# Gate products and ranks moved between other products of TensorE, and the attention's end worked by tiles and by halves of the tokens

## The chip, the cores and the metric

One core of one Trainium2 chip runs the whole program. The metric is the time of one execution on the device in microseconds (us). The engines are TensorE (PE; its weight loads are listed as PEld), VectorE (DVE), ScalarE (ACT), GpSimd (POOL) and SyncE (SP), which issues most DMA transfers.

## What is computed

A small language model's tower over 4 sequences of 512 tokens, width 256, all in float32: `h = embed(x)`, then four times `h = h + layer(layernorm(h))`:

- attention: short convolutions of q, k, v; a delta rule over time (`u_adj = u - w @ S; out = q @ S + attn @ u_adj; S = S + k.T @ u_adj`); two FIR filters; for each of the four branches (short, long, delta, direct) and each head the statistics mean, variance, mean absolute value and norm; a gate MLP on them; `o` = the branches mixed by the gate, RMS-normalised per head, times `o_w`
- product keys: `xn = v / |v| * gamma * sqrt(256)`, then scores, top-k, and two table products
- a state-space layer: `xz = x @ W_in + b_in`, a scan over time, `y = (C h + D x_proj) * silu(z)`, `y @ W_out`
- experts: two shared ones for all tokens, and 3 of 15 routed ones for each token by `top_k(softmax(x @ gW + gb))`

## The kernel before

The program handles one sequence (round) after the other, rounds 0 to 3; 512 tokens are 4 tiles of 128 partitions. Each round goes through attention, product keys ("peer"), state-space ("ssm") and experts ("moe"). After round 3 a routed stage works 38 tiles of 256 gathered rows through the 15 routed experts. In rounds 0 to 2 (`ahead` is true) the first part of the next sequence's attention (embedding, q, k, v, windows, filters, gram matrices) is woven into this round's peer, ssm and moe stages.

Each engine has its own instruction list, written out by hand, and executes it in order; semaphores in `S[...]` connect them. There is no planner: what stands behind a waiting instruction on its engine waits too. `v.step` counts an instruction of VectorE, `v.settle` waits until all counted ones are done, `v.link` does both.

What the change and the prediction touch:

- **Recurrence and statistics** (`attn_tensor`, `attn_scalar`, `attn_vector`). For tile t VectorE masks the attention (L1291), then adds to the state (L1299 or L1302); TensorE's next tile needs that state. ScalarE copies the delta output of the tile to `feats` (L1186, `do_ready`). `in_pause` puts filter taps and the statistics of the other three branches between the masks; in round 0 these reach into the tile loop, in rounds 1 to 3 they are finished before it. After tile 3 the delta branch's statistics run over all four tiles at once, five parts (L1239 to L1249), then `l2_ready` (L1311), the root, `stat_ready`. TensorE meanwhile issues products whose result nobody reads, `spare_products` (L946): 8 here.
- **The attention's end.** VectorE forms the mix of 4 tiles (L1346), adds the four branches (L1350 to L1353), squares, sums (L1356), waits for ScalarE's root (L1208), scales (L1360). TensorE fills with 15 spare products, then turns `o_tok` (L636), waits for ScalarE's two copies (L642), multiplies by `o_w` (L1106), and issues 5 more spare ones. VectorE adds the halves to `hid` (L1369) and normalises (`norm_vector`).
- **gamma** (`peer_vector`). One VectorE instruction multiplies the 128x1024 normalised rows by sqrt(256) and gamma (L1414) before TensorE turns them (L636) and ScalarE copies them out (L642, `turn_scalar`).
- **ssm_tensor**, rounds 0 to 2: projections 0 to 3, windows, the state input, four products with `w_C` (L1763), then four times a gate projection (L1736) and 16 of 64 filter products of the next sequence (`long_fir`, L775), then the output product (L1775). VectorE alternates four filter taps (L872) with one gating product (L1836) for each gate chunk.
- **moe_tensor**. `first(0)`: four chunks of the shared expert's first product (L1858), each followed by 8 of the filter products (rounds 0 to 2). Then, once VectorE has chosen the experts (`sel_ready`), the **ranks**: small products that count how many earlier tokens took each expert (L1881 to L1885), and the turned gates (L1890). VectorE makes slots of them (L1971 to L1981); GpSimd then scatters rows and marks with 24 indirect DMAs (L2015, L2020) and waits for all of them.
- **End of a round.** Every engine increments `iter_done` when it is through, GpSimd after its scatters have landed; SyncE stores `hid` (L2250), clears the semaphores (L2238) and releases all (L2239).

## Time and profile before

| | |
|---|---|
| median of 3 runs | 2475.14 us (2466.24 to 2479.53) |
| the profiled execution's own time | 2462.0 us |
| its span | 2460.2 us, mean granted clock of TensorE 0.882 |
| busy share of the span: PE, PEld, DVE, ACT, POOL | 81%, 59%, 70%, 23%, 17% |
| starts of the rounds' first VectorE mask (L1215) | 124.45, 636.87, 1145.51, 1657.37 us |
| first instruction of VectorE after round 3 (L2036) | 2143.44 us |

All positions below are us from the span's start. A row of the timeline gives start, length, engine, line, operation, output<-inputs, the count of instructions merged in it, and in brackets the idle time of the engine before it with what released it.
### The profile page before, as it was taken

How to read it: one execution, taken by the hardware profiler on the slowest of the kernel's cores; microseconds unless marked ns; L12 is line 12 of the kernel's file. 1: busy time of each engine (PE TensorE's matmuls, PEld its weight loads, DVE VectorE, ACT ScalarE, POOL GpSimd, SP SyncE). 2: the span in 40 equal slices, each digit the busy share in tenths (PEclk: the TensorE clock that was granted, in tenths of full speed). 3: DMA queues.
4: the chain of work that ended last, by engine and by line, in shares of the span. 5: the costliest groups of instructions: out<-in, count | busy, mean ns of one | idle time of the engine just before them, and what ended most of it. 6: DMA issues, size and time to landing. Idle time of an engine off the chain costs nothing. (4 is left out here: it accounts for less than half of the span.)

```text
span 2460.2 us, 36673 instructions
## 1 busy us (share of the span) xinstructions
PE 1990.2 (81%) x13128; PEld 1447.1 (59%) x13128; DVE 1725.6 (70%) x5726; ACT 572.8 (23%) x1023; POOL 420.0 (17%) x336
## 2 busy tenths in 40 slices
PE   5789881999798927997989459979984397699996
PEld 4675431866774417766944258558542384478885
DVE  3687899987756999966759999858479992212221
ACT  2343230023232310222424100324321001122221
POOL 2052000001540000006500000045000000324443
PEclk9689995999899967988999769899997598799998
DMA  8301011022010101221001010410011100178886
GB/s 198 65 1 21 18 43 69 2 69 56 14 21 3 58 30 41 69 35 35 12 9 47 15 70 1 103 35 1 9 31 31 69 2 34 38 209 215 212 220 152
DMA packets 158518, 145.38 MB, mean 59 GB/s; under 512 B 102238, under 2 KB 133698, under 8 KB 156242
## 3 DMA queue, kind: packets, MB, share of 16 engines
q1 hardware_dynamic: 114514, 74.24, 11.6%
q10 hardware_dynamic: 26752, 49.89, 6.5%
q0 software_dynamic: 17088, 19.10, 4.4%
q8 instruction: 97, 1.59, 0.3%
q14 instruction: 67, 0.55, 0.1%
HBM read 120.84 MB, written 24.46 MB: 59 GB/s over the span
## 5 line engine op out<-in xcount | busy, mean ns | idle before, releaser
L2015 POOL DMA_INDIRECT rows_d<-xn,slot_u x48 | 48.8, 1017 | 1561.6 <-DVE slot_u L1981 1548.1
L1665 PE MATMUL bank<-arena 128*128 128x256 f32 x1024 | 249.2, 393 | 0.0
L1639 PE MATMUL bank<-xT,arena 128*128 128x512 f32 x512 | 225.7, 593 | 2.3 <-ACT arena L642 2.3
L1680 PE MATMUL bank<-arena 128*128 128x32 f16 x4096 | 157.2, 192 | 68.5 <-DVE arena L1557 68.4
L1665 PEld LDWEIGHTS bank<-arena 128*128 128x128 f32 x1024 | 191.9, 195 | 23.1
L1680 PEld LDWEIGHTS bank<-arena 128*128 128x128 f16 x4096 | 152.6, 118 | 86.6 <-DVE arena L1557 62.8
L2166 DVE TENSOR_SCALAR arena<-bank,arena 128x256 f32<-128x256 f32 x76 | 37.8, 539 | 217.4 <-PE bank L2108 217.4
L872 DVE SCALAR_TENSOR_TENSOR arena<-arena,long_w 128x512 f32<-128x512 f32 x248 | 175.6, 768 | 0.2
L1381 POOL TENSOR_TENSOR arena<-arena,level_mask 128x512 f32<-128x512 f32 x96 | 136.2, 1423 | 214.8 <-SPq L2239 114.7
L1639 PEld LDWEIGHTS bank<-xT,arena 128*128 128x128 f32 x512 | 96.8, 190 | 121.4 <-issue 113.3
L1648 PE MATMUL bank<-ident,arena 128*128 128x128 f32 x48 | 12.3, 428 | 185.8 <-DVE arena L1525 106.3
L1554 DVE TENSOR_TENSOR arena<-arena,iota_x 128x2048 f16<-128x2048 f16 x128 | 155.9, 1218 | 0.0
L2219 POOL DMA_INDIRECT sum_d<-arena x76 | 118.6, 1561 | 190.3 <-DMA sum_d<-arena 108.3
L2087 PE MATMUL bank<-arena 128*128 128x256 f32 x608 | 139.3, 383 | 0.0
L2108 PE MATMUL bank<-arena 128*128 128x256 f32 x608 | 137.5, 379 | 1.2 <-DVE arena L2166 1.2
L2108 PEld LDWEIGHTS bank<-arena 128*128 128x128 f32 x608 | 115.4, 190 | 17.2 <-issue 1.6
L2131 ACT ACTIVATE arena<-bank,arena 128x256 f32<-128x256 f32 x152 | 63.8, 471 | 255.3 <-PE bank L2087 255.3
L2087 PEld LDWEIGHTS bank<-arena 128*128 128x128 f32 x608 | 114.0, 192 | 14.3
L1648 PEld LDWEIGHTS bank<-ident,arena 128*128 128x128 f32 x48 | 9.1, 221 | 190.6 <-DVE arena L1525 107.9
L1599 ACT ACTIVATE arena<-bank 128x512 f32<-128x512 f32 x128 | 76.5, 597 | 150.7 <-PE bank L1639 150.7
L968 PE MATMUL bank<-arena 128*128 128x128 f32 x768 | 108.0, 288 | 3.1 <-ACT arena L1150 3.1
L968 PEld LDWEIGHTS bank<-arena 128*128 128x128 f32 x768 | 99.5, 203 | 4.6 <-issue 4.6
(363 smaller groups left out, 3848.6 us busy)
## 6 DMA issues: line engine op xcount, KB each, us to landing
arena<-in_W ACTq DMA_DIRECT2D x76, 512.0 KB, 4.2
arena<-in_fir_long SPq DMA_DIRECT2D x8, 2048.0 KB, 11.5
arena<-in_downT SPq DMA_DIRECT2D x64, 256.0 KB, 2.7
arena<-in_up SPq DMA_DIRECT2D x16, 1024.0 KB, 8.4
arena<-rows_d ACTq DMA_DIRECT2D x38, 256.0 KB, 3.7
arena<-in_W SPq DMA_DIRECT2D x8, 1024.0 KB, 9.0
rows_d<-arena SPq DMA_DIRECT2D x15, 256.0 KB, 4.2
arena<-in_wq SPq DMA_DIRECT2D x1, 2048.0 KB, 9.3
```

The costliest lines, as they stand in the source:

```text
L872: v.step(V.scalar_tensor_tensor(acc, x, w, acc, ALU.mult, ALU.add))
L968: last = nc.tensor.matmul(B[4 + t % 2][:, h * P:(h + 1) * P], L_T[:, t, h, :], T_m[:, t, h, :], start=True, stop=True)
L1381: nc.gpsimd.tensor_tensor(L_T[:, t], M_T[:, t], spread(level_mask[:, lv, :], 1, H), ALU.mult)\
L1554: v.step(V.tensor_tensor(hx, beside(entT_x[:, tt], P), spread(iota_x[:, :, :], 1, GROUPS), ALU.is_equal))
L1599: nc.scalar.activation(grid[:, n, :], B[n % 2][:, :], ACT.Gelu).then_inc(S["down_act"], 1)
L1639: last = nc.tensor.matmul(B[n % 2][:, :], tab_d[:, (n // 2) % 2, n % 2, k, :], xT[:, k, :], start=(k == 0), stop=(k == KD - 1))
L1665: last = nc.tensor.matmul(B[6 + t % 2][:, 0:D], grid[:, j, t * P:(t + 1) * P], tab_u[:, j, :], start=(j == 0), stop=(j == XC - 1))
L1680: last = nc.tensor.matmul(B[n % 4][:, t * YC:(t + 1) * YC], hx[:, t // SIDE, :, t % SIDE], hw[:, i, t // SIDE, :, t % SIDE], start=(i == 0 ...
L2087: last = nc.tensor.matmul(bank[:, (c % 2) * TILE:(c % 2 + 1) * TILE], r_w1[:, p, k, c * P:(c + 1) * P], r_xT[:, p, k, :], start=(k == 0), ...
L2108: last = nc.tensor.matmul(B[7][:, h * D:(h + 1) * D], r_h[:, p, k, h * P:(h + 1) * P], r_w2[:, p, k, :], start=(k == 0), stop=(k == FC - 1))
L2131: nc.scalar.activation(r_h[:, p, c, :], B[1 + 2 * p + c // 2][:, (c % 2) * TILE:(c % 2 + 1) * TILE], ACT.Gelu, bias=r_b1[:, p, c:c + 1]).t ...
L2219: nc.gpsimd.indirect_dma_start(sum_d, bass.IndirectOffsetOnAxis(ap=r_marks[:, p, h, 1:2], axis=0), r_y[:, p, h, :], None, compute_op=ALU.a ...
```

## The change

The spare products become 4 (from 8), 9 (from 15) and 4 after each half (from 5 at the end). The statistics of the delta branch are taken tile by tile, each after the next tile's mask. Mix, root and scaling are done for tiles 0 and 1, then for 2 and 3, and turn, copy and output product follow for each half. gamma becomes one value per partition, loaded by two transfers in place of one, and is applied by ScalarE as it copies the turned rows; sqrt(256) goes into the length. In rounds 0 to 2 gate projections 4 and 5 stand behind the second and the fourth `w_C` product, 16 filter products stand ahead of each of the projections 6 and 7, and 32 behind them. The ranks and the turned gates stand behind the second chunk of `first(0)`. Where the removed gamma instruction had raised `ln_out`, the waits on it count one less (those in `peer_tensor`, `ssm_*`, `moe_*` are left out here), as is the removed copy of the ranks' code.

```diff
@@ -131,7 +131,7 @@
         proj = sb("proj", [EMB_LOW, D])
-        gamma = sb("gamma", [P, D])
+        gamma = sb("gamma", [P, KD])
         w_sim = sb("w_sim", [P, KD, 2 * PH * NK])
@@ -431,7 +431,8 @@
             load(sp, proj[:, :], ins["proj"])
-            load(sp, gamma[:, :], ins["gamma"].partition_broadcast(P))
+            for k in range(KD):
+                load(sp, gamma[:, k:k + 1], ins["gamma"][k * P:(k + 1) * P].rearrange("(p o) -> p o", o=1))
             load(sp, ident[:, :], ins["c_ident"])
@@ -618,7 +619,7 @@
                 v.link(nc.vector.tensor_tensor(ln_len[:, :], ln_sd[:, 1, :], ln_r[:, :], ALU.mult))
-                v.link(nc.vector.tensor_scalar(ln_len[:, :], ln_len[:, :], 1e-12, None, ALU.max))
+                v.link(nc.vector.tensor_scalar(ln_len[:, :], ln_len[:, :], 1e-12, float(D) ** -0.5, ALU.max, ALU.mult))
                 v.link(nc.vector.reciprocal(ln_len[:, :], ln_len[:, :]))
@@ -1065,7 +1066,7 @@
                 last.then_inc(S["do_ps"], 1)
-            spare_products(2, 8)
+            spare_products(2, 4)
             pe.wait_ge(S["stat_ready"], 1)
@@ -1097,17 +1098,21 @@
             last.then_inc(S["lg_ps"], 1)
-            spare_products(4, 15)
-            pe.wait_ge(S["mix_ready"], 1)
-            turn_tensor(pe, o_tok, 0, 0, 1)
-            turned(pe, 0)
-            for t in range(NT):
+            spare_products(4, 9)
+            for half in range(2):
+                pe.wait_ge(S["mix_ready"], half + 1)
                 for k in range(KD):
-                    last = nc.tensor.matmul(B[2 + t // 2][:, (t % 2) * D:(t % 2 + 1) * D], oT[:, k, t * P:(t + 1) * P],
-                                            o_w[:, k, :], start=(k == 0), stop=(k == KD - 1))
-                if t % 2:
-                    last.then_inc(S["o_ps"], 1)
-            spare_products(4, 5)
+                    for t in range(2):
+                        last = nc.tensor.transpose(B[half][:, (2 * k + t) * P:(2 * k + t + 1) * P],
+                                                   o_tok[:, 2 * half + t, k * P:(k + 1) * P], ident[:, :])
+                last.then_inc(S["turn_ps"], 1)
+                pe.wait_ge(S["turn_sb"], half + 1)
+                for t in range(2 * half, 2 * half + 2):
+                    for k in range(KD):
+                        last = nc.tensor.matmul(B[2 + half][:, (t % 2) * D:(t % 2 + 1) * D], oT[:, k, t * P:(t + 1) * P],
+                                                o_w[:, k, :], start=(k == 0), stop=(k == KD - 1))
+                last.then_inc(S["o_ps"], 1)
+                spare_products(4, 4)
@@ -1204,9 +1209,13 @@
             nc.scalar.activation(lg_e, lg_p, ACT.Exp, scale=inv_temp).then_inc(S["lg_exp"], 1)
-            act.wait_ge(S["mix_ss"], 1)
-            nc.scalar.activation(ss_sd[:, 0:NT * H], ss[:, 0:NT * H], ACT.Sqrt).then_inc(S["mix_root"], 1)
-            turn_scalar(act, oT, 0, 0, 1)
+            for half in range(2):
+                r = slice(2 * H * half, 2 * H * (half + 1))
+                act.wait_ge(S["mix_ss"], half + 1)
+                nc.scalar.activation(ss_sd[:, r], ss[:, r], ACT.Sqrt).then_inc(S["mix_root"], 1)
+                act.wait_ge(S["turn_ps"], half + 1)
+                nc.scalar.copy(oT[:, :, 2 * P * half:2 * P * (half + 1)], B[half][:, :].rearrange("p (k c) -> p k c", k=KD))\
+                    .then_inc(S["turn_sb"], 1)
         def attn_vector(dve, v, b, ahead):
@@ -1230,23 +1239,23 @@
-            def statistics(k, part):
-                f = feats[:, :, k, :].rearrange("p t (h d) -> p t h d", h=H)
-                cc = cent[:, :, k * H:(k + 1) * H, :]
-                    v.step(V.tensor_reduce(st_sum[:, :, k], f, AX_X, ALU.add))
+            def statistics(k, part, tiles=slice(0, NT)):
+                f = feats[:, tiles, k, :].rearrange("p t (h d) -> p t h d", h=H)
+                cc = cent[:, tiles, k * H:(k + 1) * H, :]
+                    v.step(V.tensor_reduce(st_sum[:, tiles, k], f, AX_X, ALU.add))
...
@@ -1282,6 +1291,11 @@
                     in_pause(n)
+            def delta_statistics(t):
+                dve.wait_ge(S["do_ready"], 2 * (t + 1))
+                for part in range(5):
+                    statistics(2, part, slice(t, t + 1))
             for t in range(NT):
@@ -1290,6 +1304,8 @@
                                     spread(causal[:, :], 1, KD), ALU.mult).then_inc(S["attn_ready"], 1)
+                if t:
+                    delta_statistics(t - 1)
                 if t < NT - 1:
@@ -1303,9 +1319,7 @@
                 in_pause(pause + 3)
-            dve.wait_ge(S["do_ready"], 2 * NT)
-            for part in range(5):
-                statistics(2, part)
+            delta_statistics(NT - 1)
             v.settle()
@@ -1342,22 +1356,40 @@
             v.link(V.tensor_tensor(lg_p[:, :, :, 0], lg_p[:, :, :, 0], spread(res_gate[:, :], 1, NT), ALU.add))
-            for t in range(NT):
-                v.step(V.tensor_tensor(mix[:, t], feats[:, t].rearrange("p k (h d) -> p k h d", h=H),
-                                       spread(lg_p[:, t].rearrange("p h k -> p k h"), 3, DH), ALU.mult))
-            v.settle()
-            mk = lambda k: mix[:, :, k].rearrange("p t h d -> p t (h d)")
-            v.step(V.tensor_tensor(mk(0), mk(0), mk(1), ALU.add))
-            v.step(V.tensor_tensor(mk(2), mk(2), mk(3), ALU.add))
-            v.settle()
-            v.link(V.tensor_tensor(o_tok, mk(0), mk(2), ALU.add))
-            v.link(V.tensor_tensor(o_sq, o_tok, o_tok, ALU.mult))
-            oh = o_tok.rearrange("p t (h d) -> p (t h) d", h=H)
-            v.link(V.tensor_reduce(ss[:, 0:NT * H], o_sq.rearrange("p t (h d) -> p (t h) d", h=H), AX_X, ALU.add))
-            V.tensor_scalar(ss[:, 0:NT * H], ss[:, 0:NT * H], 1.0 / DH, 1e-5, ALU.mult, ALU.add).then_inc(S["mix_ss"], 1)
-            dve.wait_ge(S["mix_root"], 1)
-            v.link(V.reciprocal(unit[:, 0:NT * H], ss_sd[:, 0:NT * H]))
-            V.tensor_tensor(oh, oh, spread(unit[:, 0:NT * H], 2, DH), ALU.mult).then_inc(S["mix_ready"], 1)
+            tt = lambda half: slice(2 * half, 2 * half + 2)
+            mk = lambda k, half: mix[:, tt(half), k].rearrange("p t h d -> p t (h d)")
+            oh = lambda half: o_tok[:, tt(half), :].rearrange("p t (h d) -> p (t h) d", h=H)
+            sums = lambda x, half: x[:, 2 * H * half:2 * H * (half + 1)]
+            def mix_parts(half):
+                for t in (2 * half, 2 * half + 1):
+                    v.step(V.tensor_tensor(mix[:, t], feats[:, t].rearrange("p k (h d) -> p k h d", h=H),
+                                           spread(lg_p[:, t].rearrange("p h k -> p k h"), 3, DH), ALU.mult))
+            def mix_sum(half):
+                v.settle()
+                v.step(V.tensor_tensor(mk(0, half), mk(0, half), mk(1, half), ALU.add))
+                v.step(V.tensor_tensor(mk(2, half), mk(2, half), mk(3, half), ALU.add))
+                v.settle()
+                v.link(V.tensor_tensor(o_tok[:, tt(half), :], mk(0, half), mk(2, half), ALU.add))
+                v.link(V.tensor_tensor(o_sq[:, tt(half), :], o_tok[:, tt(half), :], o_tok[:, tt(half), :], ALU.mult))
+                v.link(V.tensor_reduce(sums(ss, half), o_sq[:, tt(half), :].rearrange("p t (h d) -> p (t h) d", h=H),
+                                       AX_X, ALU.add))
+                V.tensor_scalar(sums(ss, half), sums(ss, half), 1.0 / DH, 1e-5, ALU.mult, ALU.add).then_inc(S["mix_ss"], 1)
+            def mix_norm(half):
+                dve.wait_ge(S["mix_root"], half + 1)
+                v.link(V.reciprocal(sums(unit, half), sums(ss_sd, half)))
+                V.tensor_tensor(oh(half), oh(half), spread(sums(unit, half), 2, DH), ALU.mult).then_inc(S["mix_ready"], 1)
+            mix_parts(0)
+            mix_sum(0)
+            mix_parts(1)
+            mix_norm(0)
+            mix_sum(1)
+            mix_norm(1)
             dve.wait_ge(stored, (b + 1) * 16)
@@ -1409,10 +1441,6 @@
             V = nc.vector
-
-            dve.wait_ge(S["ln_out"], NT)
-            V.scalar_tensor_tensor(xn[:, :, :], xn[:, :, :], float(D) ** 0.5, spread(gamma[:, :], 1, NT),
-                                   ALU.mult, ALU.mult).then_inc(S["ln_out"], 1)
             if ahead:
@@ -1578,7 +1606,9 @@
         def peer_scalar(act, ahead):
-            turn_scalar(act, xT, 1, 0, 1)
+            for k in range(KD):
+                act.wait_ge(S["turn_ps"], KD + k + 1)
+                nc.scalar.activation(xT[:, k, :], B[k][:, :], ACT.Identity, scale=gamma[:, k:k + 1]).then_inc(S["turn_sb"], 1)
             for kind, n in sim_and_down(ahead):
@@ -1607,7 +1637,7 @@
         def peer_tensor(pe, ahead):
-            pe.wait_ge(S["ln_out"], NT + 1)
+            pe.wait_ge(S["ln_out"], NT)
             turn_tensor(pe, xn, 1, 0, 1)
@@ -1762,13 +1792,17 @@
                     .then_inc(S["c_ps"], 1)
-            if ahead:
-                pe.wait_ge(S["window_ready"], 4)
-                for n in range(4):
+                if e % 2 and ahead:
+                    if e == 1:
+                        pe.wait_ge(S["window_ready"], 4)
+                    project(4 + e // 2, gate_banks[e // 2])
+            if ahead:
+                for n in range(2, 4):
+                    long_fir(pe, 0, 16 * (n - 2), 16 * (n - 1))
                     if n == 3:
                         pe.wait_ge(S["xz_ready"], 5)
                     project(4 + n, gate_banks[n])
-                    long_fir(pe, 0, 16 * n, 16 * n + 16)
+                long_fir(pe, 0, 32, 64)
             pe.wait_ge(S["y_ready"], DI // P)
@@ -1851,6 +1885,22 @@
             last.then_inc(S["gl_ps"], 1)
+            def ranks():
+                pe.wait_ge(S["sel_ready"], 1)
+                for t in range(NT):
+                    cols = slice(t * NE, (t + 1) * NE)
+                    last = nc.tensor.matmul(B[5][:, cols], strict[:, :], sel_b[:, t, 0:NE], start=True, stop=(t == 0))
+                    for u in range(t):
+                        last = nc.tensor.matmul(B[5][:, cols], ones_b[:, :], sel_b[:, u, 0:NE], start=False, stop=(u == t - 1))
+                for t in range(NT):
+                    last = nc.tensor.matmul(B[5][:, NT * NE:(NT + 1) * NE], ones_b[:, :], sel_b[:, t, 0:NE],
+                                            start=(t == 0), stop=(t == NT - 1))
+                last.then_inc(S["rank_ps"], 1)
+                pe.wait_ge(S["gate_ready"], 1)
+                for t in range(NT):
+                    last = nc.tensor.transpose(B[4][0:NE + 1, t * P:(t + 1) * P], gated[:, t, :], ident[:, :])
+                last.then_inc(S["gate_ps"], 1)
             def first(e):
@@ -1860,6 +1910,8 @@
                         long_fir(pe, 1, 8 * (FC * e + c), 8 * (FC * e + c) + 8)
+                    if FC * e + c == 1:
+                        ranks()
             def second(e):
```

## Rows read from the trace of the kernel before

**Rows 1.** Chain that ended last, around the start of round 3: start, length, what.

```profile
1649.44 7.22 DMA marks_d<-marks,slot_u
...
1657.37 0.70 DVE arena L1215
```

**Rows 2.** Timeline, ends of rounds 1 and 3: start, length, engine, line [idle before].

```profile
1145.51 0.69 DVE L1215 TENSOR_TENSOR arena<-arena,level_mask 128x512 f32<-128x512 f32 x1 [5.94 <-SPq L2239]
...
2138.69 0.97 POOL L2020 DMA_INDIRECT marks_d<-marks,slot_u  x1 [0.30 <-issue]
...
2143.44 0.15 DVE L2036 TENSOR_SCALAR arena<-count 128x15 f32<-128x15 f32 x1 [11.15 <-issue]
```

**Rows 3.** Timeline, ranks in the expert stage: round 1, then round 3.

```profile
1099.41 1.10 PE L775 MATMUL bank<-arena 128*64 128x8 f32 x16
...
1106.33 0.21 PE L1881 MATMUL bank<-arena,strict 128*128 128x15 bf16 x2
...
1106.88 0.22 DVE L1971 TENSOR_TENSOR arena<-bank,count 128x60 f32<-128x60 f32 x1 [8.87 <-PE bank L1885]
...
2103.74 0.69 ACT L1922 ACTIVATE arena<-bank,b_shared 128x512 f32<-128x512 f32 x1 [2.04 <-PE bank L1858]
...
2106.97 0.20 PE L1881 MATMUL bank<-arena,strict 128*128 128x15 bf16 x2
```

**Rows 4.** Timeline, VectorE: recurrence's end and statistics, round 1; last row round 0.

```profile
711.79 0.76 DVE L1291 TENSOR_TENSOR arena<-bank,causal 128x256 f32<-128x256 f32 x2 [1.40 <-PE bank L1016]
...
715.36 0.29 DVE L1299 TENSOR_TENSOR arena<-arena,bank 128x128 f32<-128x128 f32 x1 [2.81 <-PE bank L1056]
...
726.76 1.22 DVE L1239 TENSOR_REDUCE arena<-arena 128x16 f32<-128x1024 f32 x1 [3.70 <-ACT arena L1186]
728.01 0.17 DVE L1241 TENSOR_SCALAR arena<-arena 128x16 f32<-128x16 f32 x1
...
733.20 0.22 DVE L1311 TENSOR_TENSOR arena<-arena 128x64 f32<-128x64 f32 x1
...
218.15 1.22 DVE L1239 TENSOR_REDUCE arena<-arena 128x16 f32<-128x1024 f32 x1 [3.02 <-ACT arena L1186]
```

**Rows 5.** Windows: bounds, us, busy PE PEld DVE ACT POOL, PEclk, DMA.

```profile
768.40:775.10 6.70, 6.03 (x16) 4.55 (x15) 1.44 (x3) 1.00 (x2) 0.00 (x0) 0.50 0.01 4
1052.40:1078.00 25.60, 25.60 (x154) 14.89 (x153) 21.70 (x33) 4.51 (x6) 0.00 (x0) 0.73 0.00 1
199.10:215.10 16.00, 16.00 (x151) 12.60 (x152) 15.44 (x25) 3.19 (x13) 12.57 (x12) 1.00 0.27 33
```

**Rows 6.** Timeline, the attention's end, round 1.

```profile
751.33 13.14 PE L946 MATMUL bank<-w_qkv 128*128 128x512 f32 x30
...
754.68 4.63 DVE L1346 TENSOR_TENSOR arena<-arena 128x1024 f32<-128x1024 f32 x4
...
767.54 1.31 PE L636 MATMUL bank<-ident,arena 128*128 128x128 f32 x8 [3.06 <-DVE arena L1360]
...
768.23 1.24 ACT L642 COPY arena<-bank 128x512 f32<-128x512 f32 x2 [2.29 <-PE bank L636]
...
769.52 6.46 PE L1106 MATMUL bank<-o_w,arena 128*128 128x256 f32 x16 [0.68 <-ACT arena L642]
```

**Rows 7.** Timeline, round 1, state-space stage: gating, filter taps, output product.

```profile
1063.49 0.69 DVE L1836 TENSOR_TENSOR arena<-arena 128x512 f32<-128x512 f32 x1
...
1069.47 2.73 DVE L872 SCALAR_TENSOR_TENSOR arena<-arena,long_w 128x512 f32<-128x512 f32 x4
...
1076.91 0.69 DVE L1836 TENSOR_TENSOR arena<-arena 128x512 f32<-128x512 f32 x1 [0.53 <-ACT arena L1804]
...
1077.97 7.17 PE L1775 MATMUL bank<-w_out,arena 128*128 128x256 f32 x32
```

**Rows 8.** Lines L1414 and L1191 over all rounds: duration in ns, min/median/max.

```profile
L1414 DVE SCALAR_TENSOR_TENSOR xn<-xn,gamma x4: 1224/1225/1226, 272.3 to 1801.4; 128x1024 f32<-128x1024 f32 x4
...
L1191 ACT ACTIVATE arena<-bank,mlp_b x8: 703/703/704, 208.1 to 1747.2; 128x512 f32<-128x512 f32 x8
```

More of the change, by code:

```diff
@@ L1248, in statistics @@
                 else:
-                    v.step(V.tensor_reduce(st_css[:, :, k], cc, AX_X, ALU.add))
+                    v.step(V.tensor_reduce(st_css[:, tiles, k], cc, AX_X, ALU.add))
             def in_pause(n):
@@ L1725, in ssm_tensor @@
             turn = 3 if ahead else 2
-            pe.wait_ge(S["ln_out"], turn * NT + 1)
+            pe.wait_ge(S["ln_out"], turn * NT)
             turn_tensor(pe, xn, turn, 0, 1)
@@ L1843, in moe_tensor @@
             turn = 4 if ahead else 3
-            pe.wait_ge(S["ln_out"], turn * NT + 1)
+            pe.wait_ge(S["ln_out"], turn * NT)
             turn_tensor(pe, xn, turn, 2, 3)
@@ L1875, in moe_tensor @@
             first(0)
-            pe.wait_ge(S["sel_ready"], 1)
-            for t in range(NT):
-                cols = slice(t * NE, (t + 1) * NE)
-                last = nc.tensor.matmul(B[5][:, cols], strict[:, :], sel_b[:, t, 0:NE], start=True, stop=(t == 0))
-                for u in range(t):
-                    last = nc.tensor.matmul(B[5][:, cols], ones_b[:, :], sel_b[:, u, 0:NE], start=False, stop=(u == t - 1))
-            for t in range(NT):
-                last = nc.tensor.matmul(B[5][:, NT * NE:(NT + 1) * NE], ones_b[:, :], sel_b[:, t, 0:NE],
-                                        start=(t == 0), stop=(t == NT - 1))
-            last.then_inc(S["rank_ps"], 1)
-            pe.wait_ge(S["gate_ready"], 1)
-            for t in range(NT):
-                last = nc.tensor.transpose(B[4][0:NE + 1, t * P:(t + 1) * P], gated[:, t, :], ident[:, :])
-            last.then_inc(S["gate_ps"], 1)
             pe.wait_ge(S["e1_ready"], FC)
@@ L1933, in moe_vector @@
             V = nc.vector
-            dve.wait_ge(S["ln_out"], (4 if ahead else 3) * NT + 1)
+            dve.wait_ge(S["ln_out"], (4 if ahead else 3) * NT)
             v.step(V.tensor_tensor(hid[:, :, :], hid[:, :, :], xn[:, :, :], ALU.add))
```

12 lines of the change are left out of this document (6 added, 6 removed).

## Prediction

> **What bounds the kernel now.** I read four views, in this order. First the page's head and its shares: PE 81% and DVE 70% busy, so no engine is the bound over the whole, and the share says nothing about one stage. Second the chain that ended last, at the start of round 3: it does not come from TensorE or VectorE but from a DMA of the marks, 7.22 us long, after which the semaphores are cleared and VectorE begins 0.71 us after the landing (1657.37 - 1656.66) [rows 1]. Third the timeline of the round ends: in round 1 VectorE had been through for 5.94 us when it was released, that is since 1139.57; in round 3 for 11.15 us [rows 2]. **The end of a round is bound by GpSimd's 24 scatters**, and those start when the slots are known, so by the ranks. Fourth the timeline of the stages that lie before: there the work passes from engine to engine, and each microsecond taken out moves all that follows, since the peer stage behind the attention is a plain row of VectorE work.
>
> **The ranks.** In round 1 TensorE comes to the ranks at 1106.33, behind all four chunks of `first(0)`; VectorE had been waiting for them for 8.87 us, since 1098.0, so the choice of experts was long made. Behind the second chunk's filter products, which end at 1100.51, they could start then [rows 3]. The moved products are the same ones, bf16 with 15 columns, well under 1 us in all; they delay chunks 3 and 4 by what they no longer cost later, and nobody waits at the new place. Slots, and with them 24 DMAs on GpSimd's queue, start 1106.33 - 1100.5 = 5.8 us earlier. The round does not end so much earlier: VectorE ends at 1139.57 as before, since TensorE's products ahead of it are the same. Late next is then VectorE's end, SyncE's store (no row; between 0 and the 0.7 of the clearing, I take 0.4) and the clearing (0.7): 1139.6 + 1.1 = 1140.7 in place of 1145.51, **-4.8 us**, for three rounds -14.4. In round 3 there are no filter products between, and chunk 2 is ready when ScalarE starts on it, at 2103.7; the ranks stood at 2106.97 [rows 3]. That is 3.3 us earlier, and with 11.15 us of wait [rows 2] all of it counts. Sum **-17.7**. Bounds: -12 (TensorE loses 1.7 us elsewhere and becomes the bound) to -20.
>
> **Delta statistics.** The five parts over 128x1024 take from 726.76 to 733.20, 6.44 us, with nothing beside them [rows 4]. A reduction of 1024 elements takes 1.22 us and an operation of 16 takes 0.17 [rows 4]: (1.22 - 0.17)/1008 = 1.04 ns an element, so the same over one tile of 256 elements is 0.80 us less for each of five, and a tile's statistics take 6.44 - 4.0 = 2.4 us. For tile 3 alone they stay on the path: **-4.0 us**. The other three now stand in the tile loop, ahead of the state's update. In round 1 VectorE ends its masks at 712.55 and is needed at 715.36 [rows 4]: 2.81 us of room for 2.4, so they fit, by 0.4. In round 0 they do not: the window shows VectorE busy for 15.44 of 16.0 us [rows 5]. There 3 x 2.4 = 7.2 us are added, 4.0 are saved behind, and of the wait of 3.02 before the statistics [rows 4] part is used up: +0.2 to +2, I take +1. Four spare products at 3.5 us (30 records in 13.14 us are 0.44 each [rows 6], 8 records) end before `stat_ready`, as eight did. Sum 3 x -4.0 + 1 = **-11**. Bounds: -12, and +1 if the room of 0.4 us is an illusion.
>
> **gamma.** The instruction takes 1.22 us [rows 8] and TensorE's turn waits for it: -1.25 with its wait. ScalarE's copy becomes an Identity with a scale. Two copies take 1.24 us [rows 6], and an Identity of the same shape 0.70 [rows 8], so at most 1.4 for two: +0.2. **-1.05 a round, -4.2**; bounds -5 and -3.5. The second small transfer costs one more issue on SyncE in the setup, half a microsecond beside row gathers that last longer: 0, and 0.5 if that cover is gone.
>
> **Halves.** Call the start of the mix M (754.68). Before, the scaled rows are ready at M+12.85, TensorE's turn starts at 767.54, the product at 769.52 and ends at 775.98, M+21.3 [rows 6]. By halves, with 1.04 ns an element and 0.19 us for each linked operation (1.26 us from one to the next less 1.07), VectorE's row becomes: parts 2.35, sum 3.7, parts 2.3, scaling 1.0 (first half ready at M+9.3), sum 3.7, root and scaling 1.25: second half ready at M+14.2. VectorE pays 1.4 us for eight more instructions. First half on TensorE: turn and copy 1.7 us, product from M+11. Here the clock decides. TensorE is idle for 3.06 us before its turn now, and the product's 16 records take 6.46 us at a granted clock of 0.50, i.e. 1.2 GHz [rows 5, 6]. With 9 spare products in place of 15 they end at M-3.35+7.9 = M+4.5, and TensorE is idle for 4.8 us. So I take 1.2 GHz again: first product 3.4 us, to M+14.4. Then the four spare products **stand ahead of the second half**: 3.5 us at 2.4 GHz, 7 at 1.2, I take 4.2, to M+18.6. Turn and copy 1.7, product 1.75: M+22.0, against M+21.3. **+0.7 us a round, +2.8**. Bounds: -1.7 (2.4 GHz throughout, M+19.6) and +1.6 in the rounds' mean.
>
> The Trainium skill ("TensorE: Matmul & The Clock Gate", section "Why this matters for your kernels") advises against idle gaps between bursts of products, since the clock falls in them, which speaks against cutting the spare products. By that rule each round pays the 2.4 us between M+19.6 and M+22.0; without it the sum below would be 9.6 us lower. The trace agrees: the low clock above follows a gap.
>
> **Gate chunks.** From 1052.4 to 1078.0 TensorE is never idle, and its clock averages 0.73 [rows 5], so some 13.7 us of it ran at 1.2 GHz, behind the 16-row `w_C` products; at 2.4 GHz the same work takes 6.9 us less and ends at 1071.2. VectorE's gating goes from 1063.49 to 1077.60 with four taps (2.73) between; without waits a step is 2.73 + 0.65 = 3.4, and the last ends at 1074.3 [rows 7]: 3.3 us earlier. I expect the clock to hold, since half-full products now alternate with full ones. But then TensorE is idle for 3 us before the output product, behind 4 us of filter products with 8 columns, and the product (7.17 us for 32 records [rows 7]) starts at 1.2 GHz. The stretch in [rows 5] at that clock lasted 6.7 us and such a stretch costs half its length, so 0 to 3.3 us go back; I take 1.8. **-1.5 us a round, -4.5**; bounds 0 and -9.9.
>
> **Sum.** -17.7 - 11 - 4.2 + 2.8 - 4.5 = **-34.6 us** from the execution's own 2462.0, so 2427. The shown median is 13 us above that execution; on it I forecast 2475.14 - 34.6 = **2440.5 us**. Moved clock stretches elsewhere may give or take 5 us.
>
> **Rivals.**
> 1. The room in the tile loop is too small and each tile's statistics delay the state: the -12 vanish, 2452.5. For it: 0.4 us of slack. Against: no other operation is added there.
> 2. The low clock takes more: halves +1.6 a round, gate chunks 0, 5 us elsewhere: -34.6 + 3.6 + 4.5 + 5 = -21.5, 2453.6.
> 3. The clock is kind: gate chunks -3.3 a round, halves -0.1: -34.6 - 5.4 - 3.2 = -43, 2432.
> 4. The move of the ranks does not do what it says: another engine ends the rounds 0 to 2 at the old time, and only round 3 gains. -34.6 + 14.4 = -20.2, 2455.
> 5. Slower: the clock, once fallen in the attention's end, does not return in the spare products behind the first half. Then those take 7.0 us and the second half runs at 1.2 GHz (M+27.4, +6.1), the last four spare products hold up the peer's turn (+1.7) and its first scores (+3.5), 11.3 a round or 45 us; the output product of the state-space stage at 1.2 GHz throughout takes 13.8, +3.4 in three rounds. -34.6 - 2.8 + 45 + 4.5 + 10 = +22, 2497. It decides when 16 records in a row no longer bring 2.4 GHz; against it, the low window ends at 775.1, before the product's end at 775.98 and 5.6 us after its start [rows 5, 6].
>
> **Chances.** My forecast 0.55; rivals 1 to 5: 0.08, 0.14, 0.12, 0.08, 0.03. About 0.5% (12 us) is what a measurement can tell from no change. Rivals 1 to 4 all end below 2462.8, but near enough for a run's spread, so faster 0.90, same 0.07, slower 0.03. The range 2422 to 2461 holds the forecast with the bounds of its terms and most of rivals 1 to 4.
>
> **What would show it.** Right: in the profile of the changed kernel VectorE's first rank instruction comes some 6 us earlier after the turn of its stage, and its idle time before the next round's first mask falls from 5.9 to about 1; the last statistics part follows ScalarE's copy by 2.4 us; no wait stands before the state's update in rounds 1 to 3; the product of the attention's end is split by spare products. Wrong: if the state's update comes later than 2.9 us after the mask, if the gate chunks still run at 0.5, or if the rounds are longer than 501 us (now 508.6).

## The result, and the profile after

The changed kernel takes **2441.14 us** (median of 4 runs, 2439.28 to 2442.92), the kernel before beside it 2474.88 (4 runs, 2466.24 to 2479.53): a ratio of **0.9879, 95% interval 0.9848 to 0.9909**. The forecast was 2440.5. The number is right; the working behind it is right only in part, and two of its errors cancelled, which is luck. The first sign is in the profiled executions: their spans are 2460.2 and 2439.6 us, apart by 20.6 and not by the 33.7 of the medians.

All positions are us from the span's start, in the form of the rows ahead of the prediction. First the end of round 1 on VectorE and the ranks of that round, which answer to [rows 2, 3]:

```profile
1098.97 0.21 PE L1893 MATMUL bank<-arena,strict 128*128 128x15 bf16 x2
...
1099.52 0.22 DVE L2007 TENSOR_TENSOR arena<-bank,count 128x60 f32<-128x60 f32 x1 [3.09 <-PE bank L1897]
...
1137.62 0.42 DVE L2039 TENSOR_TENSOR hid<-bank,hid 128x256 f32<-128x256 f32 x1
...
1139.21 0.69 DVE L1224 TENSOR_TENSOR arena<-arena,level_mask 128x512 f32<-128x512 f32 x1 [1.18 <-SPq L2275]
```

VectorE's wait before the next round's first mask is down from 5.94 us to 1.18: the scatters no longer end the round. Then the statistics of one tile in the loop and of the last tile, round 1, against [rows 4]:

```profile
713.86 0.41 DVE L1248 TENSOR_REDUCE arena<-arena 128x4 f32<-128x256 f32 x1
...
716.76 0.29 DVE L1315 TENSOR_TENSOR arena<-arena,bank 128x128 f32<-128x128 f32 x1 [0.51 <-PE bank L1057]
...
728.15 0.42 DVE L1248 TENSOR_REDUCE arena<-arena 128x4 f32<-128x256 f32 x1 [1.41 <-ACT arena L1191]
...
730.58 0.22 DVE L1325 TENSOR_TENSOR arena<-arena 128x64 f32<-128x64 f32 x1
```

A tile's five parts take 730.58 - 728.15 = 2.43 us, and in the loop VectorE still waits 0.51 us for TensorE behind them. TensorE in the attention's end, round 1, against [rows 6]:

```profile
748.71 7.99 PE L947 MATMUL bank<-w_qkv 128*128 128x512 f32 x18
761.28 1.11 PE L1106 MATMUL bank<-ident,arena 128*128 128x128 f32 x4 [4.58 <-DVE arena L1385]
763.07 3.78 PE L1112 MATMUL bank<-o_w,arena 128*128 128x256 f32 x8 [0.67 <-ACT arena L1217]
766.64 3.73 PE L947 MATMUL bank<-w_qkv 128*128 128x512 f32 x8
770.21 0.60 PE L1106 MATMUL bank<-ident,arena 128*128 128x128 f32 x4
771.49 2.00 PE L1112 MATMUL bank<-o_w,arena 128*128 128x256 f32 x8 [0.68 <-ACT arena L1217]
773.32 3.60 PE L947 MATMUL bank<-w_qkv 128*128 128x512 f32 x8
778.42 1.09 PE L637 MATMUL bank<-ident,xn 128*128 128x128 f32 x8 [1.51 <-DVE xn L626]
780.43 8.83 PE L1649 MATMUL bank<-w_sim,xT 128*128 128x512 f32 x16 [0.92 <-ACT xT L1611]
```

VectorE's second half was ready at 766.0, and its turn starts at 770.21, **behind four spare products**. And windows over low stretches of the clock (columns as in [rows 5]):

```profile
213.90:217.40 3.50, 3.50 (x15) 1.89 (x16) 3.33 (x9) 0.00 (x0) 2.75 (x3) 0.51 0.34 36
220.80:227.60 6.80, 6.41 (x28) 4.75 (x29) 3.44 (x12) 1.18 (x5) 0.00 (x0) 0.50 0.00 0
760.10:766.90 6.80, 4.95 (x13) 3.83 (x14) 5.42 (x11) 0.79 (x2) 0.00 (x0) 0.50 0.00 0
780.60:784.00 3.40, 3.40 (x5) 1.34 (x6) 0.56 (x4) 0.00 (x0) 0.00 (x0) 0.50 0.02 5
1051.00:1070.70 19.70, 19.12 (x152) 11.55 (x151) 19.53 (x31) 5.29 (x9) 0.00 (x0) 1.00 0.00 1
1070.70:1077.50 6.80, 4.74 (x11) 3.84 (x12) 6.70 (x7) 0.21 (x1) 0.00 (x0) 0.50 1.19 207
1087.80:1094.60 6.80, 6.38 (x20) 4.59 (x20) 4.79 (x18) 3.18 (x4) 0.00 (x0) 0.50 0.00 1
```

The state-space stage runs at 2.4 GHz to 1070.7 (it had averaged 0.73 in [rows 5]). The 1.2 GHz stands now over round 0's tile loop, the first half's turn and product (760.1), the first scores (780.6), the output product (1070.7) and the MoE's first products (1087.8).

Sums over the four rounds, changed less before, each stage from the first row of one line to that of the next:

| stage | forecast | profiles |
|---|---|---|
| output product's end to the next round's start, in the last to GpSimd's last scatter (ranks) | -17.7 | -16.8, of which 3.3 are the 7.22 us transfer of [rows 1] |
| odd half's masks to the statistics' end | -11 | -8.6 (+3.5, then three times -4.0) |
| mix to the first selection (gamma and halves) | -1.4 | **+2.9** |
| `w_C` products to the output product's end (gate chunks) | -4.5 | -3.9 |
| everything else | 0 | **+5.7** |
| span | -34.6 | **-20.6** |

"Everything else" is 1.3 us ahead of the first mask, 1.6 ahead of the tile loops, 1.6 between the selection and the `w_C` products and 1.4 behind the last scatter. The unchanged kernel's second profile, in the first experiment below, is longer than its first by 0.9, 1.0, 0.8 and 0.0 in these same places, so about half of it may be what two executions differ by.

So 14 us of the forecast are missing in the profiles, and 13 us that nobody forecast came in on the median.

### The profile page after: what moved, and what is told of

The parts are those of the page before. It is cut to its first block and busy times, and to the rows that moved or that the text cites. A ratio compares the mean times of both kernels' runs of the same rounds, so it can differ in the third digit from the quotient of the medians.

```text
span 2439.6 us, 36690 instructions
## 1 busy us (share of the span) xinstructions
PE 1972.1 (81%) x13072; PEld 1442.7 (59%) x13072; DVE 1732.4 (71%) x5838; ACT 573.5 (24%) x1027; POOL 417.8 (17%) x336
```

## The experiments

The theory after reading both profiles: the ranks and the chunks work as forecast; the halves are a loss that their own spare products cause; and the kernel before pays, in most executions but not in the one profiled, for low clock stretches that the change removes. Rivals: the parts simply add up, and before's profile was a chance of another kind.

**What before's own executions differ by.** No edit.

> The kernel before, unchanged. It prices what two runs of one kernel differ by. The two profiled executions differ by 20.6 us (span 2460.2 against 2439.6), the medians by 33.7 us. If the profile of before caught a lucky execution, this one's span comes out above 2460.2, near 2470; if the profiled executions tell the truth, it stays near 2460 and the 13 us stay unexplained. Ratio 1.000 expected, 0.997 to 1.003.

2470.94 us (10 runs), ratio 0.9991, 0.9971 to 1.001. Its profile spans 2476.1 (expected near 2470), and the stage from the statistics' end to the mix takes 26.5 us in rounds 1 and 2 where before's shown profile has 21.48 everywhere. The window over the first of these stretches, and over the gating of round 1:

```profile
739.80:750.10 10.30, 10.30 (x13) 2.82 (x12) 2.77 (x4) 3.39 (x5) 0.00 (x0) 0.50 0.00 0
1064.10:1084.60 20.50, 20.50 (x86) 11.35 (x84) 14.89 (x23) 1.91 (x3) 0.00 (x0) 0.50 0.00 1
```

10.3 us of the fusion network's products at 1.2 GHz, in the same program in which the other execution had none: half of it, 5 us, is the difference of the stage. The gating's low stretch is 20.5 us here and 13.7 there. Of 28 runs of before in another comparison (2461.5 to 2481.0) two are as fast as the profiled 2462.0, of the 33 runs of this one none. **The shown profile was one of the luckiest executions.** Most of the 13 us is that: the medians of before in the four later comparisons are 2470.0 to 2473.2, so 8 to 11 us above the profiled execution, and the rest is the median of the three runs shown. The Trainium skill ("TensorE: Matmul & The Clock Gate", section "What's actually happening") says that the chip's watch over TensorE's activity runs free of the kernel, so that the count of slow products differs between runs of one kernel. The traces agree in so far as one stage of one program took 21.48 us in one execution and 26.47 in another; that the watch runs free no run here shows. The same section puts the cost of the slow start under 1% of a typical kernel; here the 28 executions of before lie 19.5 us apart, 0.8%, which is more than any single part of the change is worth.

**The ranks alone.** Before, with only the ranks behind the second chunk.

```diff
                 for c in range(FC):
...
+                    if FC * e + c == 1:
+                        ranks()
```

> The kernel before with the ranks moved among the gating's other products and nothing else. Forecast of the prediction: -17.7 us (4.8 us in each of rounds 0 to 2, 3.3 in round 3). Rival: the room behind the ranks is taken by VectorE's and TensorE's own end of the round, which the profile after shows 1.18 us before the next start: then about -3.4 us a round, -13.6 in all. Rival that the move does not shift the round ends: within 3 us of before.

2474.33 us (12 runs), **ratio 1.0011, 0.9998 to 1.0023**: nothing. Yet its profile shows the move at work. VectorE before the next rounds' masks, after rounds 0 and 1:

```profile
639.93 0.69 DVE L1215 TENSOR_TENSOR arena<-arena,level_mask 128x512 f32<-128x512 f32 x1 [1.19 <-SPq L2241]
...
1149.01 0.69 DVE L1215 TENSOR_TENSOR arena<-arena,level_mask 128x512 f32<-128x512 f32 x1 [1.18 <-SPq L2241]
```

From the `w_C` products to the next start round 1 takes 88.3 us against 93.1 before, the 4.8 forecast. Rounds 0 and 2 take 94.7: there the gating's products stand at 1.2 GHz for 20.5 us (13.7 in round 1), and products late in the MoE stage for 6.8 us more (616.2 to 623.0 in round 0). Up to the output product's end, and from there to the last hidden add, these rounds take 35.9 and 57.6 us where round 1 has 32.7 and 54.4. So do two rounds of the unchanged kernel's second profile (94.6, 94.8). **Where the clock is low, VectorE ends the round anyway, and the ranks give nothing.** The rest went into the mix stage: all three of its rounds are long (26.48, 28.08, 26.47). All 12 runs have a mean clock of 0.869 to 0.872, where before's 33 have 0.870 to 0.881. Why the move makes the long rounds more frequent stays open.

**The statistics alone, gamma alone, the gate chunks alone.**

```diff
-            spare_products(2, 8)
+            spare_products(2, 4)
...
+                if t:
+                    delta_statistics(t - 1)
```

> The kernel before with the delta's statistics by tiles (and 4 spare products instead of 8 in that loop) and nothing else. Prediction: -4.0 in each of rounds 1 to 3, +1 in round 0: -11 us. The changed kernel's trace says +3.5 in round 0: -8.5 us. A theory of the clock adds to it: in two more profiled runs of the kernels before and with the ranks alone the stage from the logits to the mix took 26.5 us instead of 21.5 in five of eight rounds, with a low stretch of 10.2 us in front of it, and never in rounds 1 to 3 of the three profiles that have the tile statistics. If those statistics also end that, the median falls by 10 us more, to about -19 against before's median, and no round shows 26.5. Rival: it falls by 8 to 11 us only, and rounds with 26.5 appear.

```diff
-            load(sp, gamma[:, :], ins["gamma"].partition_broadcast(P))
+            for k in range(KD):
+                load(sp, gamma[:, k:k + 1], ins["gamma"][k * P:(k + 1) * P].rearrange("(p o) -> p o", o=1))
...
```

> The kernel before with gamma applied by ScalarE when it copies the turned rows. Prediction: -1.05 us a round, -4.2 in all. Rival: the shorter path lets the first score products start at 1.2 GHz (4.36 to 6.05 us from scores to selection, as in the changed kernel), +0.6 a round net: 0 to +3 us in all.

```diff
+                if e % 2 and ahead:
+                    if e == 1:
+                        pe.wait_ge(S["window_ready"], 4)
+                    project(4 + e // 2, gate_banks[e // 2])
...
```

> The kernel before with the gate's chunk products put among the state update's products and nothing else. Prediction: -1.5 us in rounds 0 to 2, -4.5 in all, worked out against profiled rounds of 32.73 us from C to the end of the output product. The further profiles of unchanged gating show 35.88 us in four of six such rounds, with a low stretch of 20.5 us instead of 13.7; with the new order it is 31.4 in all nine. So against the median of before it should bring 1.3 to 4.5 a round, about -10 in all. The end of the round shows too: with 35.88 the MoE's part takes 57.6 us instead of 54.4, so another 1 to 3 us a round may go. Rival: -4.5 or less.

| kernel | median, us | ratio to before, 95% |
|---|---|---|
| statistics alone | 2462.50 (11 runs) | 0.9968, 0.9953 to 0.9983 |
| gamma alone | 2467.26 (10 runs) | 0.9976, 0.9956 to 0.9995 |
| gate chunks alone | 2466.27 (12 runs) | 0.9979, 0.9964 to 0.9994 |

With the ranks' +2.7 us the four make -16 us (-7.9, -5.9, -5.2), and the kernel with all four but without the halves, below, is 43 us faster than before. **The rival that parts add up is out.** In the statistics' profile rounds 1 to 3 take 21.41 + 21.48 us to the mix; round 0 takes 29.23 + 24.82 against 46.93 before, +7.1, which eats more than half of the 12. The -19 expected of it did not come (-8 to -10). Gamma alone saves 0.9 to 1.1 a round in rounds 0 to 2, as forecast. The chunks alone save 1.35 us up to the output product's end (31.37), and the MoE stage gives it back (55.9 for 54.4), so the next round starts no sooner. Round 1's end, in the profile of the chunks alone:

```profile
1141.06 0.42 DVE L2007 TENSOR_TENSOR hid<-bank,hid 128x256 f32<-128x256 f32 x1
1146.88 0.69 DVE L1215 TENSOR_TENSOR arena<-arena,level_mask 128x512 f32<-128x512 f32 x1 [5.40 <-SPq L2243]
```

VectorE waits 5.4 us for the scatters still, and the round takes 92.7 us from `w_C` to the next start (93.1 before). Of the chunks' -5 us on the median (-10 was expected) about 2 are, by estimate, rounds at the low clock that no longer occur: `w_C` to the output product's end takes 35.8 us or more in six of the 15 profiled rounds with the old order (and 29.6 and 30.8 in two), and 31.3 to 31.5 in all 27 with the new. The rest was not placed.

**Chunks and ranks together.** Both edits shown above, on the kernel before.

> The kernel before with both moves in TensorE's order: the gate's chunk products among the state update's, and the ranks among the gating's. Alone the ranks gave nothing (1.001) and the chunks -6 us (0.998). Theory: the ranks pay only where VectorE and TensorE end the round at the full clock (54.4 us from the output product's end to the last hidden add, as in three of the eight rounds 0 to 2 of the three profiles with the old chunk order in which it could be 57.6 instead), and the new chunk order is what keeps them there: so the ranks now bring 4.3 to 4.7 a round in rounds 0 to 2 and 3.4 in the last, and the two together -22 us (2450), three times the sum of the two alone. Rival: the two add up, -5 us (2467).

```profile
1144.28 0.41 DVE L2009 TENSOR_TENSOR hid<-bank,hid 128x256 f32<-128x256 f32 x1
1145.87 0.69 DVE L1215 TENSOR_TENSOR arena<-arena,level_mask 128x512 f32<-128x512 f32 x1 [1.18 <-SPq L2245]
```

2456.10 us (4 runs), **0.9928, 0.9904 to 0.9952**: -17.8 us, where the two alone add to -2.5. All three rounds now take 88.4 to 88.5 us from `w_C` to the next start, 4.6 less than before's rounds 0 and 1. Expected was -22; this profile, the slowest of the four runs, still has mix stages of 28.08, 28.08 and 26.52.

**Which part ends those.** Over all profiled kernels, rounds 1 to 3: with the statistics in one piece and 8 spare products (six profiles) the mix stage was long, 24.8 to 28.1 us, in **10 of 18** rounds, 2.95 us over 21.48 in the mean. Six of the ten are in the two profiles with the ranks moved; in the four with the ranks in their old place it is 4 of 12, 1.5 us in the mean or 4.6 an execution, and that is the figure for the kernel before. With statistics by tiles and 4 spare products (eight profiles) it is 21.47 to 21.49 in **24 of 24**. Round 0 does not follow: there the stage is 21.5 us in all six profiles of the first group, and 24.8 us in two of the four with tiles and 4. What of the two does it in rounds 1 to 3, the earlier `stat_ready` or the fewer products, was not separated.

**The halves undone.** The changed kernel with mix, scaling, turn and product in one piece.

```diff
-            spare_products(4, 9)
-            for half in range(2):
-                pe.wait_ge(S["mix_ready"], half + 1)
+            spare_products(4, 15)
+            pe.wait_ge(S["mix_ready"], 1)
...
```

> The changed kernel with the attention's end in one piece again (mix, norm, turn, product, and the spare products 15 and 5 as they were). The prediction priced the halves at +0.7 us a round, so undoing them gives -2.8 us in all against the changed kernel. The stages of the profile say +0.2 a round for mix to hid add, and a further -1.6 a round if the first score products stand at the full clock again, as they did before: -7 us in all. If the halves are a gain that the low clock hides, it is slower than the changed kernel instead, by 0 to 4 us.

2428.43 us (5 runs, 2428.12 to 2430.48), ratio **0.9825, 0.9801 to 0.9848**: 12.7 us faster than the changed kernel, nearly twice the 7 expected; the spans of the two profiles differ by the same 12.7. Its attention's end, TensorE, round 1:

```profile
763.18 1.09 PE L637 MATMUL bank<-ident,arena 128*128 128x128 f32 x8 [3.06 <-DVE arena L1366]
765.00 5.41 PE L1107 MATMUL bank<-o_w,arena 128*128 128x256 f32 x16 [0.73 <-ACT arena L643]
770.24 4.46 PE L947 MATMUL bank<-w_qkv 128*128 128x512 f32 x10
775.34 1.09 PE L637 MATMUL bank<-ident,xn 128*128 128x128 f32 x8 [0.64 <-DVE xn L626]
```

Mix to selection is 31.39 us against 34.43 in the changed kernel: 1.35 by the last hidden add, 1.69 over the first scores, which keep 2.4 GHz. It is also 2.3 below before's 33.68, where gamma accounts for 1.05: with the other parts in place the low stretch over the product is 3.4 us long, not 6.8, and the product takes 5.41 us instead of 6.46.

**The halves, spare products at the tail.**

```diff
-                spare_products(4, 4)
+            spare_products(4, 5)
```

> The changed kernel, but the 8 spare products that stand between the two halves are left out and 5 stand behind the second half. Their results are used by nothing. Theory: the second half's turn waited 4.2 us for spare products (rows ready at 766.0, turn at 770.21), so 3 to 4 us a round come off, unless the clock falls for lack of products: -12 us in all against the changed kernel. Rival: without them TensorE stands at 1.2 GHz in the second half's turn and product and in the first scores, which takes 3 to 4 us a round back: within 3 us of the changed kernel.

The 8 of this text are records: four products stood between the halves and four behind them.

```profile
766.96 3.78 PE L1112 MATMUL bank<-o_w,arena 128*128 128x256 f32 x8 [0.67 <-ACT arena L1217]
770.53 0.81 PE L1106 MATMUL bank<-ident,arena 128*128 128x128 f32 x4
772.01 1.99 PE L1112 MATMUL bank<-o_w,arena 128*128 128x256 f32 x8 [0.68 <-ACT arena L1217]
773.84 4.46 PE L947 MATMUL bank<-w_qkv 128*128 128x512 f32 x10
778.95 1.09 PE L637 MATMUL bank<-ident,xn 128*128 128x128 f32 x8 [0.65 <-DVE xn L626]
```

2428.27 us (6 runs), 0.982, 0.9797 to 0.9843: -12.9 against the changed kernel, as expected. Mix to selection is 29.37 us, 5.1 less than changed and **2.0 less than in one piece**; the clock is back after the first half's product without any spare product. But the round is no shorter than in one piece (498.34 and 498.33 us): 1.9 us are given back around the start of the state-space stage, where the low stretch is 6.8 us (1030.4 to 1037.2) instead of 3.4.

**Round 0.** The changed kernel with round 0's statistics in one piece; then with them by tiles and 8 spare products; then in one piece with 8, on top of the version with the halves undone.

```diff
-                if t:
+                if t and b:
...
```

> The changed kernel, with the delta's statistics of round 0 in one piece at the end as before. The changed kernel's round 0 takes 28.96 us from the odd half's products to the statistics' end where before took 25.45, with low stretches at 213.9 and 220.8 us: +3.5, where the prediction had +1. Theory: without them in the loop the clock holds and round 0 is back at 25.4: -3.5 us against the changed kernel. Rival: the clock falls because only 4 spare products stand in the loop, not 8: then the low stretches stay, and it is within 1 us of the changed kernel or slower.

```diff
-            spare_products(2, 4)
+            spare_products(2, 4 if b else 8)
```

> The changed kernel with 8 spare products behind the attention's tiles in round 0, as before, instead of 4; rounds 1 to 3 keep 4. With the statistics in one piece in round 0 and 4 spare products (the run before this one) the tile loop was back at 25.44 us, but the next stage rose from 21.48 to 26.60. Theory S, the missing spare products let the clock fall: with 8 the low stretches go, and round 0 takes about 26.5 + 21.5 instead of 28.96 + 21.48: -2.5 us. Theory T, in round 0, where VectorE sets the loop's pace, the statistics' parts between the tiles stretch TensorE's pauses, and the clock falls in the loop before any spare product is reached: it stays at 28.96 or rises by up to 1 us, and the low stretches still begin at 213 to 215 us.

> The best of the parts: the changed kernel with the attention's end in one piece (2428.4 us), and with round 0's statistics in one piece and 8 spare products behind its tiles, as the kernel before had them. The first version took 30.08 + 21.72 us in those two stages of round 0; the kernel before took 25.45 + 21.48 in its profiled runs. Expected -4.9 us: 2423.5, and faster than the changed kernel by 17.6. Rival: the clock falls in round 0 all the same, one stage later, and it stays within 1 us of 2428.

| round 0 | loop's stage, us | mix stage, us | low stretches before the mix | median |
|---|---|---|---|---|
| changed: tiles, 4 | 28.96 | 21.48 | 213.9 to 217.4, 220.8 to 227.6 | 2441.14 |
| one piece, 4 | 25.44 | 26.60 | 225.0 to 238.7 | 2445.72 |
| tiles, 8 | 28.96 | 24.93 | 215.1 to 228.7 | 2443.98 |
| one piece, 8 (halves undone) | 25.47 | 24.82 | 229.0 to 235.8 | **2424.87** |

The two versions on the changed kernel gained nothing: the first was expected at -3.5 us and its median lies 4.6 above the changed kernel's (2440.49 to 2447.54; the profile is its fastest run), the second is 2.8 above. With the statistics in the loop the clock falls there with 4 products and with 8, and the loop takes 28.96 to 30.08 us in all five profiles that have them there, so theory T holds for the loop's stage. What the 3.5 us consist of, the rows of VectorE from the last mask on show, before, then changed:

```profile
214.39 0.75 DVE L1291 TENSOR_TENSOR arena<-bank,causal 128x256 f32<-128x256 f32 x2
218.15 1.22 DVE L1239 TENSOR_REDUCE arena<-arena 128x16 f32<-128x1024 f32 x1 [3.02 <-ACT arena L1186]
...
221.05 0.75 DVE L1305 TENSOR_TENSOR arena<-bank,causal 128x256 f32<-128x256 f32 x2
227.32 0.42 DVE L1248 TENSOR_REDUCE arena<-arena 128x4 f32<-128x256 f32 x1 [3.23 <-ACT arena L1191]
```

From the first mask to the last the loop takes 5.0 us more, two tiles' statistics, for VectorE shows no wait there. Behind the statistics' start 4.0 are saved. Together that is the +1 of the prediction. From the last mask to the statistics' start it is 6.3 us instead of 3.8, although the third tile's statistics stand in a wait: TensorE's products on which ScalarE's copy waits run at a granted clock of 0.50 there (1.00 before). **Those 2.5 us are the clock.**

In one piece the clock holds in the loop, but falls one stage later in both profiles, which takes the saving back. That is not bound to the edit: the kernel of the next experiment, which is the last version up to that point, shows 25.45 + 21.48. The last version (5 runs, 2424.36 to 2428.34) is 3.6 us below that with the halves undone (expected 4.9), ratio **0.9808, 0.9788 to 0.9827**; the intervals of the two overlap. Its median is the lowest here, 48 us below before and 16 below the changed kernel.

**Filling the gating.** On that version, spare products between the last filter products.

```diff
-                long_fir(pe, 0, 32, 64)
+                pe.wait_ge(S["xz_ready"], 6)
+                for first, end, spare in ((32, 44, 2), (44, 56, 2), (56, 64, 1)):
+                    long_fir(pe, 0, first, end)
+                    spare_products(7, spare)
```

> The version of the run before this one (2424.9 us), with five spare products of 512 columns among the last 32 filter products of the gating's tail in rounds 0 to 2, where TensorE waits 2.6 us for VectorE before the output product in any case. In all ten rounds with the new chunk order the clock stands at 1.2 GHz from about 1 us before VectorE's last row, behind 64 filter products of 8 columns, and the 32 products of the output take 9.4 us instead of the 7.17 that they take at the full clock. Theory: it is the thin filter products and the pause behind them that cost the clock, so with the spare products the stretch goes: from C to the end of the output product 29.1 instead of 31.4 us, -2.3 a round, and 1.4 more where the MoE's first products keep the clock too: -7 to -11 in all, 2414 to 2418. Rival: the pause is too long or the products too few, the low stretch stays or moves by some us onto the MoE's products: within 2 us of 2424.9.

Round 1 without the spare products (the version before this one), then with them:

```profile
1060.90 3.90 PE L776 MATMUL bank<-arena 128*64 128x8 f32 x64
1067.44 9.43 PE L1788 MATMUL bank<-w_out,arena 128*128 128x256 f32 x32 [2.64 <-DVE arena L1849]
...
1059.18 1.56 PE L776 MATMUL bank<-arena 128*64 128x8 f32 x24
1060.68 1.98 PE L947 MATMUL bank<-w_qkv 128*128 128x512 f32 x4
1062.59 1.10 PE L776 MATMUL bank<-arena 128*64 128x8 f32 x16
1063.62 1.13 PE L947 MATMUL bank<-w_qkv 128*128 128x512 f32 x2
1064.58 7.07 PE L1791 MATMUL bank<-w_out,arena 128*128 128x256 f32 x32
```

2428.03 us (5 runs, 2422.18 to 2436.46), 0.984, 0.9823 to 0.9857, where -7 to -11 was expected: no gain. The clock does what the theory says: the stretch is gone, and the output product takes 7.07 us instead of 9.4. The 1.4 us on the MoE's first products did not come: their low stretch of 6.8 us is still there (1077.2 to 1084.0), and the output product's end to the last add is 55.8 to 55.9 us as without them. And the stage is 31.28 us against 31.37. My error: two records are one product, as the text ahead says, so five products take 4.9 us, not the half. They fill the 2.6 us of waiting and push the output product back by the 2.3 that it then saves. By that duration two such products would fit; that was not tried.

## Why the prediction was right, and where it was not

- **Ranks** (-4.8 a round, -3.3 in the last). The mechanism was right: VectorE's wait fell to 1.18 where "about 1" was forecast. The step "VectorE ends at 1139.57 as before, since TensorE's products ahead of it are the same" failed by 1.4 us, and the chunks alone show the same 55.9, so it is theirs: the MoE's first products have a low stretch of 6.8 us instead of 3.4, and output product's end to last add is 55.8 us instead of 54.4. It is -3.4 a round. Rival 4 did not come in the changed kernel, but is what happens to the ranks without the chunks, in two of three rounds.
- **Statistics** (-4.0 in three rounds, +1). The -4.0 came to 0.02 us, the room of the loop too; rival 1 fell. Round 0 was mis-sized: +3.5. VectorE's work in it came to the +1 of the sum; the 2.5 on top are TensorE's low clock behind the last mask, which the sum did not have.
- **gamma** (-1.05) is right: 0.9 to 1.1 alone. In the changed kernel it is lost to the first scores, which start at 1.2 GHz.
- **Halves** (+0.7 a round): right in sign, mis-sized; they cost 3.0. The working to the product's end held: forecast M+22.0, in the trace 773.49 - 752.05 = 21.4. What failed is the M+21.3 that it was set against, a figure of before's profile: with the other parts in place one piece ends at M+20.1 (765.00 + 5.41 - 750.32). And the text stopped at that product; behind it stand the 1.7 of the scores. The spare products ahead of the second half, which the text put in bold, were the cause.
- **Gate chunks** (-1.5): -1.3, with the low clock over the output product (9.5 us for 7.17) as forecast. That the value of the ranks hangs on them was not seen; the two were summed as independent, and so was the 1.4 us that the MoE stage gives back behind them.
- **The median.** The step "on it I forecast 2475.14 - 34.6" took the 13 us between profile and median for an offset that stays. A good part of it is clock that before loses in other executions: its mix stage was long in 2 of the 6 rounds 1 to 3 of its own two profiles, and the change ends that; the changed kernel's profile and median agree within 0.4 us (2441.46 and 2441.14). By estimate, the profiles' 20.6, the mix stages' 4.6 and the low gatings' 1.9 (three rounds, 0.4 of them, 94.7 - 93.1) make 27 of the 33.7. Another 2 to 5 are that the four runs of before here have a median of 2474.9, where the later comparisons have 2470.0 to 2473.2; the rest is not placed. So the forecast erred by 14 us one way and 13 the other, and that it hit is luck. A forecast of the ranks alone by the same working would have said -17.7, and alone they gave none of it.

## What to carry to other kernels

Profile the kernel before more than once: where profile and median lie apart by more than a run's noise, look for stages whose time differs between executions, and ask of each part of a change whether it ends or feeds them. Price a term in the state in which the other terms leave its neighbours, not against the old profile; here the ranks were worth 0 or 4.8 us a round by the clock of the stage beside them. Put filler products where the engine waits anyway: ahead of work that was ready, four of them cost this kernel 3 us a round. Count them by duration of a whole product.

## What was unexpected of the hardware

The same program loses 5 us in one stage in some rounds and nothing in others: the mix stage of rounds 1 to 3 took 26.47, 26.48 and 21.48 us in one profile of the kernel before and 21.48 three times in the other. So it can differ from round to round within one execution. In the other kernels it was up to 28.08.

TensorE's records may cover a stretch wholly and the clock falls all the same: behind the last 32 filter products of 8 columns (64 records, 3.9 us without a gap) and a pause of 2.6 us it stood at 1.2 GHz in all 24 profiled rounds 0 to 2 with the new chunk order and no filler. It fell 0.3 to 0.7 us after the last of these products, so only that much of the pause stood before the fall. With five products of 512 columns (ten records) among them and no pause it was at 2.4 GHz in three of three. Thin products and pause went together here; the early fall speaks for the products, but which one it is stays open.
